# Eight-core attention and feed-forward block: one transfer for the scale vectors, single-store waits, three token buffers

### What does this kernel compute?

```python
xn  = layernorm(x)                                  # x: (16, 2048, 1024)
qkv = xn @ Wqkv.T + bqkv
att = softmax(mask + scale * q @ k.T) @ v           # 64 rows (4 x 16 heads) per batch entry
x   = x + att @ Wproj.T + bproj                     # "residual" below
h = silu(xn @ w1.T * w1_s) * (xn @ w2.T * w2_s)     # 1024 -> 4096
h = gelu(h @ h1.T * h1_s)                           # 4096 -> 4096
h = gelu(h @ h2.T * h2_s)
out = x + h @ w3.T * w3_s                           # 4096 -> 1024
```

### What does the change do?

The seven small vectors are joined on the host and come in one transfer, issued first on ScalarE's queue. ScalarE's GELUs in the first layer (h1) wait for one residual store each at pairs 0, 4, 8 and 12, where all eight stores were waited for at pair 0. The tokens of the next tile have three buffers in zK; the normalised tokens have two, one behind them and one in t1. Loads, normalisation and transposes of the next tile start one pair of w3 earlier. On the sync queue, loads of `part`, of x and stores of `out` are interleaved.

```diff
-    vecs_in = {k: nc.dram_tensor(k, [P, n], F32, kind="ExternalInput").ap() for k, n in VECN.items()}
+    vecs_in = nc.dram_tensor("vecs", [P, sum(VECN.values())], F32, kind="ExternalInput").ap()
-    xt = zt[K_][:, 0:4096].bitcast(F32).rearrange("p (s c) -> p s c", c=D)
-    xn_tm = zt[K_][:, 4096:6144].rearrange("p (s c) -> p s c", c=D)
+    xt = zt[K_][:, 0:6144].bitcast(F32).rearrange("p (s c) -> p s c", c=D)
+    xn_tm = (zt[K_][:, 6144:7168], t1b[:, 0:1024])
...
 sync, load_x(t, g):
-                if g >= 2:
-                    s.wait_ge(d_xn, n - 1)
+                if g >= 3:
+                    s.wait_ge(d_xn, n - 2)
-            for k in VECN:
-                s.dma_start(out=vec[k][:, :], in_=vecs_in[k]).then_inc(lv, 16)
-                for b in range(4):
-                    ... load of part, block b
-                if t + 1 < NT:
-                    for g in range(len(GROUPS[t + 1])):
-                        load_x(t + 1, g)
-                for g in range(4):
-                    ... stores of out, chunks g and g + 4, after d_o 16 * t + 4 * (g + 1)
+                load_part(t, 0)
+                load_part(t, 2)
+                xg = range(len(GROUPS[t + 1])) if t + 1 < NT else ()
+                for g in xg[0:3]:
+                    load_x(t + 1, g)
+                load_part(t, 1)
+                load_part(t, 3)
+                store_out(t, 0)
+                for g in xg[3:5]:
+                    load_x(t + 1, g)
+                store_out(t, 1)
+                for g in xg[5:7]:
+                    load_x(t + 1, g)
+                store_out(t, 2)
+                store_out(t, 3)
 tensor, place (pair, product) of the transposes of groups 0 to 6:
-                                for xg, at in enumerate(((2, 0), (2, 3), (3, 0), (3, 2), (3, 4), (3, 5), (3, 6))):
+                                for xg, at in enumerate(((1, 6), (2, 1), (2, 4), (3, 0), (3, 3), (3, 4), (3, 6))):
 vector:
+                def norm(t, g, i):        # after combine(t, 2, g, i), for the next tile
+                    at = 6 * g + i        # groups 0 to 6: (step of statistics, step of applying them)
+                    ((8, 10), (10, 11), (12, 14), (15, 16), (17, 18), (19, 20), (21, 22))
-                        if ln and g == 1: ln_stats(t + 1, 0) ... (by hand, pairs 1 to 3)
 scalar:
+            s.dma_start(out=vecs[:, :], in_=vecs_in).then_inc(lv, 16)
-                            if q == t * NPAIR:
-                                for b in range(4):
-                                    s.wait_ge(ps[b], 16 * (t + 1))
+                            if L == 0 and g % 4 == 0:
+                                s.wait_ge(ps[g // 4], 16 * (t + 1))
-                            if q == t * NPAIR:
-                                for b in range(4, 8):
-                                    s.wait_ge(ps[b], 16 * (t + 1))
+                            if L == 0 and g % 4 == 0:
+                                s.wait_ge(ps[4 + g // 4], 16 * (t + 1))
 ... (the order of ln_rstd and xn_copy in pairs 1 to 3 of w3 follows)
```

More of the change, by code:

```diff
@@ L85, in build_nc @@
     wsum = sb("wsum", [P, 5, 2048], BF16)
-    t1 = sb("t1", [P, 4, HM], BF16)
+    t1b = sb("t1", [P, 4 * HM], BF16)
+    t1 = t1b[:, :].rearrange("p (s t) -> p s t", t=HM)
+    xn_tm = (zt[K_][:, 6144:7168], t1b[:, 0:1024])
     Xb = sb("Xb", [P, HM], F32)
     Yb = sb("Yb", [P, HM], F32)
-    vec = {k: sb("v_" + k, [P, n], F32) for k, n in VECN.items()}
+    vecs = sb("vecs_sb", [P, sum(VECN.values())], F32)
+    vec = {k: vecs[:, sum(list(VECN.values())[:i]):sum(list(VECN.values())[:i + 1])] for i, k in enumerate(VECN)}
     bq8 = sb("bq8", [P, 8], F32)
@@ L118, in build_nc @@
         wl = [sem("wl%d" % i) for i in range(NRAW)]
-        xl = [sem("xl0"), sem("xl1")]
+        xl = [sem("xl%d" % i) for i in range(3)]
         x0 = [sem("x0_%d" % i) for i in range(6)]
@@ L145, in x_tile @@
         def x_tile(n):
-            return xt0[n] if n < GBASE[1] else xt[:, n % 2, :]
+            return xt0[n] if n < GBASE[1] else xt[:, n % 3, :]
         def xn_tile(n):
-            return xn0[n] if n < GBASE[1] else xn_tm[:, n % 2, :]
+            return xn0[n] if n < GBASE[1] else xn_tm[n % 2]
         def qk_tile(t, n):
@@ L223, in load_x, with load_part, store_out @@
                 off, gs = GROUPS[t][g]
-                if g >= 2:
-                    s.wait_ge(d_xn, n - 1)
-                s.dma_start(out=xt[0:gs, n % 2, :],
-                            in_=x_in[BEGIN[t] + off:BEGIN[t] + off + gs, :]).then_inc(xl[n % 2], 16)
+                if g >= 3:
+                    s.wait_ge(d_xn, n - 2)
+                s.dma_start(out=xt[0:gs, n % 3, :],
+                            in_=x_in[BEGIN[t] + off:BEGIN[t] + off + gs, :]).then_inc(xl[n % 3], 16)
+            def load_part(t, b):
+                s.wait_ge(ps[2 * b], 16 * (t + 1))
+                s.wait_ge(ps[2 * b + 1], 16 * (t + 1))
+                z = zf[B_ if b < 2 else E_]
+                s.dma_start(out=z[:, 2 * (b % 2):2 * (b % 2) + 2, 0:TOKS[t]],
+                            in_=feat(part_d, t, 2 * b, 2)).then_inc(pl[b], 16)
+            def store_out(t, g):
+                for half, oc in ((0, g), (1, g + 4)):
+                    s.wait_ge(d_o, 16 * t + 4 * (g + 1))
+                    z = zf[B_ if half == 0 else E_]
+                    s.dma_start(out=feat(out_d, t, oc, 1), in_=z[:, g:g + 1, 0:TOKS[t]]).then_inc(ou[oc], 16)
             def feat(dram, t, oc, n):
@@ L497, in ln_stats @@
                 else:
-                    v.wait_ge(xl[s], 16 * (n // 2 - 2))
+                    v.wait_ge(xl[n % 3], 16 * (n // 3 - 1))
                 if n >= 2:
@@ L610, in scaled_bias @@
             def scaled_bias():
-                v.wait_ge(lv, 16 * len(VECN))
+                v.wait_ge(lv, 16)
                 v.tensor_scalar(out=bq8[:, :], in0=vec["bqkv"][:, 0:8], scalar1=0.125, scalar2=None,
@@ L767, in _ @@
                         weight_sum(t, 0, 0, (n - 5) // 2)
+                def norm(t, g, i):
+                    at = 6 * g + i
+                    for o, (stats, apply) in enumerate(((8, 10), (10, 11), (12, 14), (15, 16), (17, 18), (19, 20),
+                                                        (21, 22))):
+                        if at == apply:
+                            ln_apply(t, o)
+                    for o, (stats, apply) in enumerate(((8, 10), (10, 11), (12, 14), (15, 16), (17, 18), (19, 20),
+                                                        (21, 22))):
+                        if at == stats:
+                            ln_stats(t, o)
                 for L in range(3):
@@ L784, in _ @@
                         combine(t, L, g, 0)
+                        if ln:
+                            norm(t + 1, g, 0)
                         if begins:
@@ L791, in _ @@
                             input_sum(t, nL, "S1", 1)
[L792 to L796, removed]
                         combine(t, L, g, 1)
+                        if ln:
+                            norm(t + 1, g, 1)
                         if begins:
@@ L805, in _ @@
                             input_sum(t, nL, "S1", 2)
-                        if ln and g == 3:
-                            ln_apply(t + 1, 4)
-                            ln_stats(t + 1, 5)
                         combine(t, L, g, 2)
+                        if ln:
+                            norm(t + 1, g, 2)
                         if begins:
@@ L816, in _ @@
                             input_sum(t, nL, "S7", 1)
[L817 to L823, removed]
                         combine(t, L, g, 3)
+                        if ln:
+                            norm(t + 1, g, 3)
                         if begins:
@@ L831, in _ @@
                             input_sum(t, nL, "S4", 0)
-                        if ln and g == 3:
-                            ln_apply(t + 1, 6)
                         combine(t, L, g, 4)
+                        if ln:
+                            norm(t + 1, g, 4)
                         if begins:
@@ L843, in _ @@
                             weight_sum(t, nL, ngr, 3)
[L844 to L847, removed]
                         combine(t, L, g, 5)
+                        if ln:
+                            norm(t + 1, g, 5)
                         if L == 2:
@@ L857, in _ @@
                             weight_sum(t, nL, ngr, 4)
[L858 to L861, removed]
         @block.scalar
@@ L900, in _ @@
                     if n == 0 and t == 0:
-                        s.wait_ge(lv, 16 * len(VECN))
+                        s.wait_ge(lv, 16)
                         s.wait_ge(d_c, 1)
@@ L964, in _ @@
                                 ln_rstd(t + 1, 1)
+                                xn_copy(t + 1, 0)
                             elif g == 2:
-                                xn_copy(t + 1, 0)
+                                ln_rstd(t + 1, 2)
                                 xn_copy(t + 1, 1)
```

(14 more changed lines are left out.)

### What does the profiler show before the change?

The page is one execution under the profiler, slowest core; times in us unless marked ns, Lnnn a source line. Parts: engine busy times, 40 slices in busy tenths (PEclk is TensorE's granted clock), DMA queues, the critical chain, the costliest instruction groups (busy, mean ns, idle before and its releaser), DMA issues.

```text
span 5017.8 us, 80527 instructions; the slowest of 8 cores (4982.5 to 5017.8 us)
## 1 busy us (share of the span) xinstructions
PE 4899.5 (98%) x30064; PEld 2748.7 (55%) x30064; DVE 2635.7 (53%) x3301; ACT 961.4 (19%) x1519; POOL 512.3 (10%) x978
## 2 busy tenths in 40 slices
PE   6989999999999999999999999999999999999999
PEld 3556656555555555555555555555555555555555
DVE  2644554736545447365454473554644736546446
ACT  2311111133111111331111113311111133111110
POOL 1001111100111111001111110011111100111110
PEclk9999999999999999999999999999999999999999
DMA  6677677845765668557656685575566845765665
GB/s 110 107 138 118 110 119 116 174 85 104 146 105 96 120 104 163 108 104 144 108 95 121 105 164 108 103 150 102 100 118 105 166 98 107 150 106 100 115 108 124
DMA packets 166919, 592.51 MB, mean 118 GB/s; under 512 B 19088, under 2 KB 19088, under 8 KB 166544
## 3 DMA queue, kind: packets, MB, share of 16 engines
q0 software_dynamic: 138496, 503.39, 59.9%
q1 hardware_dynamic: 28048, 83.98, 5.2%
HBM read 1057.05 MB, written 33.55 MB: 217 GB/s over the span
## 4 chain that ended last, share of the span: by engine, by line
PE 92%; DMA 4%; DVE 2%; issue 1%; ACT 0%; SPq 0%; DVEq 0%; ACTq 0%; POOL 0%; POOLq 0%
PE PS L343 65%; PE PS L457 18%; PE PS L374 4%; PE PS L392 2%; PE PS L474 2%; DMA part<-zJ 2%; DMA zK<-x 1%; DMA v_w3s<-w3s 1%; DMA raw<-wts 1%; DMA zJ<-xf 0%; DVE wsum L533 0%; PE PS L428 0%; PE PS L286 0%; DVE zF L562 0%; DVE zJ L562 0%
## 5 line engine op out<-in xcount | busy, mean ns | idle before, releaser
L533 DVE TENSOR_TENSOR wsum<-raw 128x2048 bf16<-128x2048 bf16 x900 | 1094.4, 1217 | 226.7 <-PE PS L343 144.6
L216 POOL DMA_DIRECT2D raw<-wts x958 | 506.3, 529 | 4454.3 <-PE PS L343 1798.7
L457 PE MATMUL PS<-zJ,raw 128*128 128x416 bf16 (+1 forms) x5120 | 899.0, 338 | 10.7 <-issue 10.5
L596 DVE TENSOR_TENSOR Xb<-PS,Xb 128x416 f32<-128x416 f32 (+1 forms) x540 | 315.3, 584 | 899.2 <-PE PS L343 897.4
L457 PEld LDWEIGHTS PS<-zJ,raw 128*128 128x128 bf16 x5120 | 498.1, 98 | 398.1 <-issue 19.8
L343 PE MATMUL PS<-zA,wsum 128*128 128x416 bf16 (+1 forms) x2880 | 528.1, 337 | 3.5 <-DVE wsum L533 2.2
L343 PE MATMUL PS<-zB,wsum 128*128 128x416 bf16 (+1 forms) x2560 | 475.6, 340 | 20.8 <-ACT zJ L953 20.8
L343 PE MATMUL PS<-zE,wsum 128*128 128x416 bf16 (+1 forms) x2560 | 469.4, 337 | 3.8 <-DVE wsum L533 2.1
L343 PEld LDWEIGHTS PS<-zA,wsum 128*128 128x128 bf16 x2880 | 280.9, 98 | 221.7 <-issue 6.2
L596 DVE TENSOR_TENSOR Yb<-PS,Yb 128x416 f32<-128x416 f32 (+1 forms) x360 | 210.1, 584 | 314.8 <-PE PS L343 314.8
L343 PEld LDWEIGHTS PS<-zB,wsum 128*128 128x128 bf16 x2560 | 252.1, 99 | 218.6 <-issue 28.7
(11 more groups left out here) (106 smaller groups left out, 3909.8 us busy)
## 6 DMA issues: line engine op xcount, KB each, us to landing
raw<-wts POOLq DMA_DIRECT2D x960, 512.0 KB, 6.5
zK<-x SPq DMA_DIRECT2D x24, 512.0 KB, 8.5
zK<-xf SPq DMA_DIRECT2D x8, 832.0 KB, 6.5
zJ<-xf SPq DMA_DIRECT2D x8, 832.0 KB, 15.1
part<-zK SPq DMA_DIRECT2D x16, 416.0 KB, 16.0
part<-zJ SPq DMA_DIRECT2D x16, 416.0 KB, 20.4
zB<-part SPq DMA_DIRECT2D x8, 832.0 KB, 6.8
zE<-part SPq DMA_DIRECT2D x8, 832.0 KB, 11.2
```

What stands on the lines that cost most here:

```text
L216: g.dma_start(out=raw[:, slot_of(u), :], in_=wts[u, :, :]).then_inc(wl[slot_of(u)], 16)
L457: mm = pe.matmul(out=PS[:, 2 * w + h, 0:Th], lhsT=raw[:, slot_of(u), k * 256 + hi * P:k * 256 + (hi + 1) * P], rhs=xn[:, k, h * Th:(h + 1) ...
L533: v.tensor_tensor(out=wsum[:, i, :], in0=a, in1=b, op=op).then_inc(d_ws, 1)
L596: v.tensor_tensor(out=op[0], in0=op[1], in1=op[2], op=op[3]).then_inc(d_cb, 1)
```

### What were the times without the change?

| | before |
|---|---|
| runs, us | 5014.9, 5103.62, 5708.7 (median 5103.62) |
| profiled execution, us | 5019.53 |
| its span (slowest core, number 4), us | 5017.8 |
| spans of the eight cores, us | 4982.5 to 5017.8 |
| granted TensorE clock, mean by core | 0.995 to 0.998 |
| PE busy | 4899.5 us, 98% |
| VectorE busy | 2635.7 us, 53% |
| ScalarE busy | 961.4 us, 19% |
| DMA | mean 118 GB/s |

### What was expected?

The prediction took TensorE to bound the kernel, busy for all but about 118 of 5017.8 us. Gains of 23 + 19 + 5 + 13 + 3 = 63 us led to a forecast of 4953 us, range 4928 to 4992.

### What happened to the run time?

Change in run time: -1.1%.

| | before | changed |
|---|---|---|
| runs that are compared, us | 5014.9, 5021.9 | 4961.05, 4961.66, 4965.28 |
| ratio, 95% interval | | 0.9889 (0.986 to 0.9918) |
| spans of the eight cores, us | 4982.5 to 5017.8, mean 4997.9 | 4939.5 to 4959.2, mean 4952.1 |
| granted clock, mean by core | 0.995 to 0.998 | 0.999 to 1.000 |
| PE busy on the slowest core, us | 4899.5 | 4887.8 |

The changed kernel is 1.1% faster, some 56 us. (Medians over all runs, 5062.76 and 4963.47 us, also hold runs in which one die had a lower clock, and are not compared.) A second set of runs of the same changed kernel on another chip gave 0.9891 (0.9854 to 0.9927).

A forecast was written before the change was run, and what follows sets the result against it.

The forecast's parts named there:

- within 2%: Whole kernel: time within 2% of the kernel before, chance 0.91; faster by over 2% 0.07, slower by over 2% 0.02.
- The start: Before QK: with the vectors in one early transfer, QK begins near 27 instead of 50.5 us; 23 us gained.
- The residual stores: Start of h1: waiting for one store, not eight, removes nearly all of TensorE's 20.8 us wait for zJ; 19 us gained.
- The clock: After waits at the start and h1, and at tile ends: less time at a lower granted clock; 5 and 3 us gained.
- The tile ends: Seven waits for ScalarE's copies, 19.3 us: third buffer and earlier start give token loads 14 us more; 13 us gained.
- The slower side: In w3: token loads behind stores come late, TensorE stalls 20 us at each of four ends; kernel ends near 5035 us.

The follow-up runs named there:

- the token part alone: Kernel before with only the token buffers, the order of loads and the spread of normalisation and transposes changed; 0.9989 (0.9938 to 1.0039), median 5000.7 us.

### Why was the prediction nearly right in time and wrong in one term?

The forecast added up to 63 us less than a span of 5017.8, which is 4955 us, and named 4953; measured were 4961 to 4965 us, a ratio of 0.9889 (0.986 to 0.9918), about 56 us. The direction, the range (4928 to 4992) and "within 2%" held. The main cause of the gain is the idle time of TensorE between stages that went: 22.9 us at the start and 22.0 us in the stretches from h1 to the next tile in the mean over cores, and some 13 us more on the slowest core, because the cores now end within 20 us of each other and not within 35. From slowest core to slowest core the sum is this: the three waits that the change was to shorten fell by 56.8 us, where 55 were forecast; TensorE's busy time fell by 11.7, where 8 were forecast; and a wait of TensorE for VectorE's combines in w3, for which the forecast had no term, grew by 10.5, from 4.6 to 15.1.

- **The start, forecast 23 us: right.** The forecast had VectorE standing at the scaled bias until the last of seven small vectors landed at 40 us, and QK beginning near 27 once one early transfer replaced them. QK began at 28.2 us in the mean, from 51.1, and the kernel with this part alone took 0.9953 (0.9927 to 0.9978) of the time. What held the vectors was in the main their number: seven transfers of 4 to 16 KB, issued within 6 us, landed over 18 us; joined into one of 84 KB but left in the old place, they landed 18.8 us after their issue, and QK began at 33.0. The Trainium skill, "DMA: Bandwidth & Descriptors", section "Queues, rings and completion order", says that each DMA engine takes turns between the queue rows with work, a packet at a time; the trace agrees: in the kernel before the vectors landed at 22.2, 26.2, 29.4, 32.4, 35.5, 38.7 and 40.0 us, whatever their size, and the six weight units of GpSimd's queue between them, at 25.1, 27.8, 31.2, 34.5, 37.3 and 39.8 us, one for one.
- **The residual stores, forecast 19 us and some clock: right in kind, sized on one core.** The forecast had h1's first GELUs wait for the last of eight stores, so that waiting for one would remove nearly all. The wait of TensorE for the GELU into zJ fell from 20.8 to 1.0 us between the two slowest cores. But 20.8 was the largest of eight; the others had 2.7 to 19.3, mean of all 12.2. With the single-store waits alone the kernel took 0.9970 (0.9953 to 0.9988) of the time, 12.5 us less in the mean.
- **The clock, forecast 8 us in two terms: small, and of the right order.** The forecast counted TensorE's slower stretches after such waits. PE's busy time on the slowest core fell by 11.7 us for the same 30064 matmuls, and the granted clock of its stretches there is 1.00 at a tile's end where one was 0.94. How that splits between the stages no run shows.
- **The tile ends, forecast 13 us beside 3 of clock, with new waits of TensorE put at nothing: this is the step that failed.** The forecast said that nothing is added to TensorE's work, and that is so, with 30064 matmuls in both; but it left no term for a new wait. What the earlier tokens were to take away they took: the waits of the transposes for ScalarE's copies went from 19.3 to 3.8 us, all of it left at the start. The same edit brought a new wait into w3. The weights of w3's second pair land late, VectorE's weight sum holds back the combine behind it, and TensorE waits for Xb and Yb, the buffers of these combines: 0.6 us in the mean over cores before, 6.8 after, and 12 on three of them, the slowest among these. With the token part alone it was 4.7 us, with the vectors alone 0.5 and with the single-store waits alone 0.6. On the slowest core 11.8 us of a forecast 16 were given back, and this is more than the 7 us by which the sum was too large; that it was only 7 is in part luck, as TensorE's busy time fell by more than the forecast had. The forecast had seen the danger only in token loads that come late, not in what the new order does to the weights, though in the kernel before a weight sum early in w3 already stood 3.59 us for them.
- **The slower side (late token groups under w3) did not come:** in the changed kernel VectorE waited at most 1.4 us on a core for a token load under w3. With the third token load and two of `part` moved behind the first stores of `out` it did come: the transposes waited some 16 to 21 us a core, and the cores' mean rose by 28.7 us.

**What stays open.** The token part of the edit brings the new wait; which of its transfers does is not shown. With the third token load issued some 21 us later the wait was 3.9 us in the mean, where it was 6.8 and 5.6 in two profiles of the changed kernel and 0.6 before. So that load seems to be a part of the cause, but it still went out before the late weights had landed. The first stores of `out` now go out 23 us after the first load of `part`, not 72, and so ahead of the late weights too; the kernel before stored as early in its last tile, where no tokens are loaded, and had none of the wait there. No run moved the stores back beside the new token loads. Two of the changed kernel's cores had the wait in the last tile too (1.9 and 2.3 us). In the six profiles of kernels with three token buffers one core of each pair (0 and 1, 2 and 3, 4 and 5, 6 and 7) had 4.8 to 12.1 us of it and the other 2.4 or less, save for the pair 4 and 5 in two of them, where both had 5.1 or more; which core it was changed. The Trainium skill, "HBM Reference", section "Specifications (TRN2)", says that the two cores of a domain share its bandwidth; that would fit cores of a pair that reach w3 more in step than before, but no run here sets the two cores of a pair apart, and it is only argued.

### What carries over to other kernels?

Read idle time from all cores before pricing it: a wait caused by landing transfers differs from core to core (2.7 to 20.8 us here), and only the slowest core's total counts, which in turn is no longer the same core after the change. When loads move earlier, look at what is loaded in that same stretch and at how close its consumer stands: here VectorE already waited for weights 3.59 us early in w3, and the new order of loads and stores turned that into waits of TensorE. Join small transfers that stand among large ones: here each of 4 to 16 KB landed 1.3 to 4.0 us behind the one before it, whatever its size. When a load is held back to test it, read in the trace when it went out and when the transfer it was to spare had landed.

### Not expected

- Seven transfers of 4 to 16 KB cost 22.9 us of a 5 ms kernel, some 18 of them by their number alone.
- The benefits add up nearly, but not quite: alone, the three parts took 23.3, 12.5 and 15.8 us off the cores' mean, 51.6 together; all at once 45.8.
- A token load of 512 KB, 10.4 us in the median, took 24.84 us when it went out behind two of `part` that were still under way.
